# One 640-column slot compare for five edge tiles in the ranking stage of a graph layer

### Which function is being tuned?

```python
h = relu(_ln(x @ W1 + b1, g1, bt1))
row, col = (edge_index[0], edge_index[1])
h_src = h[row]
ef = concatenate([h_src, h[col]], axis=1)
edge_weights = sigmoid(relu(ef @ We1 + be1) @ We2 + be2)[:, 0]
aggr = segment_sum(edge_weights[:, None] * h_src, col, num_segments=n)
gate = sigmoid(concatenate([h, aggr], axis=-1) @ Wg + bg)
h_new = gate * aggr + (1.0 - gate) * h
out = _layernorm(x + _ln(h_new, g2, bt2))
```

### What was edited?

For each five tiles VectorE writes the five slot one-hots with one `tensor_tensor` compare, in which the slot numbers stand as a broadcast operand, in place of five `tensor_scalar` compares. The wait for the five buffers stands once ahead of it, for all five, in place of one wait for each tile. The rows of words are written tile by tile as before.

```diff
+        def place_slots(eng, batch, t):
+
+            return eng.tensor_tensor(at_slot, iota_bf[:, :].unsqueeze(1).to_broadcast([P, FILL, P]),
+                                     place_f[:, batch, 0, t:t + FILL].unsqueeze(2).to_broadcast([P, FILL, P]), ALU.is_equal)
+
         def place_tile(eng, c, i, batch, t, column):
 
-            eng.tensor_scalar(at_slot[:, i, :], iota_bf[:, :], place_f[:, batch, 0, t:t + 1], None, ALU.is_equal)
             return eng.tensor_scalar(at_tile_word[:, i, 0:SLOT_TILES[c]], iota_sb[:, 0:SLOT_TILES[c]], place_f[:, batch, 1, t:t + 1],
                                      lo_dl_word[:, ds(column, 1)], ALU.is_equal, ALU.mult)
...
                             if k % 4 >= 2:
+                                t0 = (k % 4 - 2) * FILL
+                                dve.wait_ge(tile_psum, r * ROUND_TILES + (column + t0 + FILL))
+                                place_slots(dve, j, t0)
                                 for i in range(FILL):
-                                    t = (k % 4 - 2) * FILL + i
-                                    dve.wait_ge(tile_psum, r * ROUND_TILES + (column + t + 1))
+                                    t = t0 + i
                                     place_tile(dve, c, i, j, t, r * ROUND_TILES + (column + t)).then_inc(tile_set, 1)
```

### What does the profiler show before the change?

The page is one execution under the profiler, slowest core; times in us unless marked ns, Lnnn a source line. Parts: engine busy times, 40 slices in busy tenths (PEclk is TensorE's granted clock), DMA queues, the critical chain, the costliest instruction groups (busy, mean ns, idle before and its releaser), DMA issues.

```text
span 1733.2 us, 49022 instructions
## 1 busy us (share of the span) xinstructions
PE 1285.1 (74%) x12092; PEld 1099.9 (63%) x12093; DVE 1359.2 (78%) x6492; ACT 766.9 (44%) x2507; POOL 1252.4 (72%) x1304
## 2 busy tenths in 40 slices
PE   6757777777776777497777777777777768777874
PEld 6745555555565555487776667666666667676763
DVE  7888888888888888487687877877777777777776
ACT  5633222322222223355555555555555555555543
POOL 4277777777777777777777777777777777777772
PEclk9868889888989888798999998999999999999997
DMA  6765555555555555666666666666666666666663
GB/s 170 209 200 151 152 149 156 151 151 151 154 150 153 148 149 151 181 189 188 180 185 182 182 185 194 182 180 181 185 180 184 188 192 183 182 182 183 181 185 83
DMA packets 224039, 297.39 MB, mean 172 GB/s; under 512 B 47110, under 2 KB 169946, under 8 KB 223806
## 3 DMA queue, kind: packets, MB, share of 16 engines
q0 software_dynamic: 61440, 167.85, 34.1%
q1 hardware_dynamic: 161568, 128.76, 26.0%
q10 hardware_dynamic: 992, 0.33, 0.1%
HBM read 280.48 MB, written 15.64 MB: 171 GB/s over the span
## 4 chain that ended last, share of the span: by engine, by line
POOL 45%; issue 20%; DVE 18%; PE 6%; DMA 6%; DVEq 2%; SPq 1%; POOLq 1%; ACT 1%; ACTq 0%
POOL region L898 45%; DMA region<-node_table,idx_stage 3%; DVE relu_dot L544 3%; DVE psum L539 2%; PE psum L559 2%; DVE parts L576 2%; PE psum L534 1%; DMA idx_stage<-src_idx 1%; DVEq L1565 1%; DVE parts L575 1%; DVE onehotT L518 1%; DVE rank L1602 1%; DVE xT L1600 1%; DVE xT L1581 1%; DVE aggrT L563 1%
## 5 line engine op out<-in xcount | busy, mean ns | idle before, releaser
L898 POOL DMA_INDIRECT region<-node_table,idx_stage x1280 | 1232.9, 963 | 422.3 <-issue 415.6
L549 ACT ACTIVATE weight<-score,be_bc 128x4 f32<-128x4 f32 x321 | 95.7, 298 | 832.6 <-DVE relu_dot L544 818.6
L559 PE MATMUL psum<-weighted,region 128*128 128x128 f32 x2576 | 400.2, 304 | 0.6 <-DVE aggrT L563 0.6
L534 PE MATMUL psum<-b_window,onehotT 128*128 128x128 bf16 x3840 | 298.8, 233 | 122.2 <-DVE onehotT L518 122.0
L553 ACT ACTIVATE weighted<-psum,weight 128x128 f32<-128x128 bf16 x1284 | 367.1, 369 | 25.3 <-PE psum L522 9.0
L559 PEld LDWEIGHTS psum<-weighted,region 128*128 128x128 f32 x2576 | 355.0, 213 | 0.7 <-ACT weighted L553 0.7
L534 PEld LDWEIGHTS psum<-b_window,onehotT 128*128 128x128 bf16 x3840 | 248.8, 105 | 144.9 <-DVE onehotT L518 140.3
L544 DVE SCALAR_TENSOR_TENSOR relu_dot<-psum,we_bc 128x128 bf16<-128x128 f32 x1284 | 296.7, 288 | 11.0
L539 DVE TENSOR_TENSOR psum<-psum,region 128x512 f32<-128x512 f32 x321 | 221.8, 691 | 47.6 <-SPq L742 45.0
L616 PE MATMUL psum<-parts 128*128 128x128 f32 x784 | 140.5, 304 | 141.4 <-DVE parts L610 140.6
L563 DVE TENSOR_TENSOR aggrT<-aggrT,psum 128x128 f32 x322 | 91.8, 285 | 175.4 <-issue 108.6
(11 more groups left out here) (191 smaller groups left out, 1458.9 us busy)
## 6 DMA issues: line engine op xcount, KB each, us to landing
node_bc<-node_rows SPq DMA_DIRECT2D x323, 128.0 KB
b_window<-b_table SPq DMA_DIRECT2D x323, 96.0 KB
parts<-slot_rows SPq DMA_DIRECT2D x50, 512.0 KB
region<-node_table,idx_stage POOLq DMA_INDIRECT x1280
parts<-node_table SPq DMA_DIRECT2D x50, 128.0 KB
b_table<-parts SPq DMA_DIRECT2D x7, 672.0 KB, 5.6
node_table<-h_all SPq DMA_DIRECT2D x7, 448.0 KB, 3.9
node_table<-aggrT SPq DMA_DIRECT2D x7, 448.0 KB, 3.0
```

The source lines that it names most:

```text
L534: last = eng.matmul(ps_z[i][:, t, :], onehotT[:, i, t, :], b_window[:, window, k, :], start=(k == 0), stop=(k == 2))
L559: last = eng.matmul(ps_sum, ring[:, slot * TILES + t, D:2 * D], weighted[:, i, t, :], start=(t == 0), stop=(t == TILES - 1))
L898: pool.indirect_dma_start(out=ring[:, k * TILES + t, :], out_offset=None, in_=table[:, :], in_offset=bass.IndirectOffsetOnAxis(ap=idx_stag ...
```

### How fast was the old version?

| | before |
|---|---|
| median of 3 runs | 1733.22 us (1732.82 to 1734.84) |
| the profiled execution | 1735.01 us, span 1733.2 us |
| VectorE busy | 1359.2 us (78%) |
| TensorE matmul / weight load busy | 1285.1 us (74%) / 1099.9 us (63%) |
| GpSimd busy | 1252.4 us (72%) |
| ScalarE busy | 766.9 us (44%) |
| chain of waits, largest shares | GpSimd 45%, issue 20%, VectorE 18% |

### What did the forecast say?

GpSimd's gathers, end to end from 115 to 689 us (455 x 1.26 is 572 us), were taken to set the end; 1733.2 - 0.4 gave 1732.8 us, with a range from 1729.5 to 1736.0.

### Did it help?

The edit hardly moved the run time (+0.50%).

The kernel became slower: 1741.40 us, the median of 5 runs (1739.64 to 1746.10), against 1733.22 us before; the ratio is 1.0050, with a 95% interval from 1.0039 to 1.0061. The profiled execution has a span of 1737.8 us (1739.64 us by the clock of the runs, the shortest of the five), 4.6 us above the span before, while the medians are 8.2 us apart: the trace accounts for 4.6 us, and the rest lies in runs that have no trace.

What follows compares the result with a forecast made beforehand.

Steps and rivals of the forecast that it cites:

- the gathers set the pace: From 115 to 689 us, GpSimd's 455 row gathers stand end to end, 1.26 us each, 572 of 574 us.
- the cost on VectorE: From 115 to 689 us, 60 compares of 0.82 us (49 us) replace 300 (77 us): up to 28 us less of records.
- On the path to the end lies none of this: VectorE's saving, up to 28 us of records, is off the path, save what shortens the gathers' few real waits.
- The sum: Gathers from 115 to 689 us: 455 x 1.26 is 572 us; whole kernel: 1733.2 - 0.4, so 1732.8 us.
- 0 to 4 us of gain: Shorter real waits of GpSimd's gathers, for a list of indices (3.0 us) and in twelve short waits (3.7 us).
- The way to slower that was named: TensorE's first matmul of each five waits longer, 60 x 0.56 is 34 us, perhaps 10 pass: 1743 us; chance of slower 0.07.

### Why was the prediction wrong?

**The main cause.** The fused compare of 640 columns has two inputs in SBUF, and a gather that starts while it runs doesn't get on until it is through. A gather that started 0.18 us after a compare took 1.46 us, one that started 0.69 us after it 0.95 us, and both ended 1.64 to 1.65 us after the compare's start. The gathers stand end to end and set the end of the kernel, so what they lose is added to the time. With the column numbers read from PSUM in place of SBUF, and all else as in the change (order, waits, and 0.82 us for a compare), those gathers took 0.95 us again, and the time was 1.0002 of the kernel before (0.9993 to 1.0012), where the change gave 1.0050 (1.0039 to 1.0061). By the traces, the 450 gathers from the 31st to the 480th are late, beyond 0.949 us each, by 3.2 us in the kernel before, by 13.1 us after the change, 8.1 of them in the 29 gathers that started in a compare, and by 3.3 us with one input in PSUM.

The Trainium skill's page "SBUF — State Buffer", section "Who interferes with whom", has this rule: a VectorE instruction with two SBUF inputs contends with a GpSimd instruction that reads SBUF, as its second input comes through a read interface that the two engines share. The gather reads its list of indices from SBUF, and the two forms of the compare agree: 1.46 us with two SBUF inputs, 0.95 us with one. The same section tells of a probe in which `tensor_copy` stalled a DMA of GpSimd's and `tensor_tensor` didn't, and infers a reason for it; here a `tensor_tensor` did hold an indirect DMA, by up to 0.52 us a gather, and the measurement decides.

**Right: the gathers set the pace.** The prediction said that they are issued end to end and set the end. After the change GpSimd's waits for slots of the ring that the gathers fill and for lists of indices were still only 3.3 us, and the time followed the gathers.

**Right: the cost on VectorE.** The 640-column compare was put at 0.82 us, from the slope between a 490- and a 128-column instruction; it took 0.823 us. VectorE lost 27.6 us of records (77.0 to 49.4), and that alone brings nothing, as forecast: the form with one input in PSUM, whose compares come to 49.3 us, ended at 1.0002 of the kernel before.

**The step that failed.** "On the path to the end lies none of this", since the change acts on VectorE alone. The sum took a gather's 0.95 us as fixed, 455 times 1.26 us, and asked only whether a gather would start late. It had no term for a gather that lasts longer because of what VectorE runs beside it. In the profiled execution the gathers became 9.7 us longer, and 4.6 us of that were left in the span; by the medians the kernel lost 8.2 us. As possible had been seen 0 to 4 us of gain (the wait of 3.0 us for a list of indices did go).

The missing term stood in the trace of the kernel before, at the very instruction by which the prediction priced the new compare. That `tensor_tensor` of 490 columns, 665 ns, also has both inputs in SBUF, and 11 gathers that started in it took 1.01 to 1.27 us, each ending 1.48 to 1.50 us after its start. A `tensor_tensor` of the same length with one input in PSUM (663 ns) held none of the 10 that started in it; they took 0.95 us. One of each, from the timeline of the kernel before:

```profile
222.69 0.66 DVE L1581 TENSOR_TENSOR xT<-iota_sb,xT 128x490 bf16<-128x490 f32 x1
...
222.92 1.26 POOL L898 DMA_INDIRECT region<-node_table,idx_stage  x1 [0.30 <-issue]
...
327.36 0.66 DVE L1600 TENSOR_TENSOR xT<-psum,xT 128x490 f32<-128x490 f32 x1
...
327.66 0.95 POOL L898 DMA_INDIRECT region<-node_table,idx_stage  x1 [0.30 <-issue]
```

**The way to slower that was named.** It was to end at 1743 us, through TensorE getting the first one-hot of five later and ring slots coming free too late. The time was near (1741.4 us), but by luck; the mechanism was not that: GpSimd's waits fell from 6.7 to 3.3 us, and the kernel with one input in PSUM, in which TensorE gets its first operands just as late (the first row of words ends 1.14 us after VectorE starts on five tiles, against 1.13 us after the change), lost nothing. Such waits do come where VectorE has more to do: with an extra compare of 640 columns from PSUM in the kernel before, GpSimd's idle time rose from 422.3 to 442.9 us and the time by 1.1%.

**Left open.** With VectorE's instructions of the kernel before, but the five one-hots written ahead of the five rows of words and one wait for all, the kernel took 0.9% longer than before, with runs from 1734.6 to 1754.4 us; with five two-tensor compares in that order it took 0.9% longer too. Only one of the shorter runs of each has a trace, and in it the gathers took 958 and 959 ns. What the long runs lose isn't known. The fused compare with one input in PSUM, in the same order, has no such loss. Whether it is spared because VectorE takes less time for five tiles (2.37 us, against 2.49 us with the single compares) was not tried. Nor does a trace show where the changed kernel's longer runs lose more than the 4.6 us of the profiled one.

### What carries over to other kernels?

Where GpSimd's gathers set the pace, look at what VectorE's instructions read, not only at how long they take: here a long `tensor_tensor` with both inputs in SBUF held the gathers that started while it ran until it was through, and with one input moved to PSUM it held none. When an engine is called off the path, ask also whether it can lengthen the instructions that are on it. The spread of their durations tells, set against what ran beside the long ones, often before anything is changed.

### What did the runs show of the hardware?

- A gather of 128 rows by indirect DMA occupied GpSimd for 0.95 us, with 0.30 us to the next, and was held by up to 0.65 us by a two-tensor compare of 0.82 us from SBUF (by up to 0.52 us in the changed kernel, where the earliest started 0.18 us into it); the same compare with one input in PSUM held none of 35.
- Who came first held the other: gathers that started 0.040 to 0.045 us after the compare kept 0.95 us and the compare took 0.90 us, while those from 0.046 us on were held. A gather already under way when the compare began was never lengthened (49 of them).
- The trains of five rows of words behind a compare (`tensor_scalar`, float32, SBUF to SBUF) also make gathers late, though less: 4.0 us in all after the change, in 87 gathers, by 0.12 us where a gather started 1.21 us after the compare. In the kernel with one input in PSUM, whose time was as before, they still made 2.5 us.
- In the ranking stage VectorE's 81 us without a record are not free: 49 us more of records cost 16 to 21 us, as GpSimd's waits for lists and ring slots or as held gathers.
